# A six-layer local-attention transformer: feed-forward weights asked for behind the token shift, and gates placed one or two slots on

**Profile.** One profiled execution on the slowest core, in us unless ns is written; L12 is line 12 of the kernel. 1 busy time (PEld: TensorE's weight loads), 2 busy tenths in 40 slices (PEclk: granted clock), 3 DMA queues, 4 the chain that ended last, 5 costly groups with the idle time before them and its releaser, 6 DMA issues.

```text
span 1731.2 us, 77366 instructions
## 1 busy us (share of the span) xinstructions
PE 1604.9 (93%) x30202; PEld 1142.8 (66%) x30202; DVE 1418.7 (82%) x2865; ACT 1366.8 (79%) x4765; POOL 1301.3 (75%) x1071
## 2 busy tenths in 40 slices
PE   5689999999899999999999999999899999999997
PEld 4566666666666676666666666766666666666665
DVE  7887887887888888879878788888788788887864
ACT  3387887977878878779788788788797887887873
POOL 2498877788688788787887787887778877867760
PEclk9799999999999999999999999999999999999999
DMA  4122222232222222322222222223222222222221
GB/s 113 33 71 55 62 68 51 62 76 53 70 56 64 57 68 64 74 50 63 64 55 70 66 65 57 56 63 77 59 65 62 58 48 67 59 56 55 53 50 38
DMA packets 205145, 106.13 MB, mean 61 GB/s; under 512 B 33910, under 2 KB 202356, under 8 KB 204788
## 3 DMA queue, kind: packets, MB, share of 16 engines
q1 hardware_dynamic: 202676, 100.14, 23.9%
q10 hardware_dynamic: 2112, 1.05, 0.2%
HBM read 18.38 MB, written 1.05 MB: 11 GB/s over the span
## 4 chain that ended last, share of the span: by engine, by line
PE 64%; ACT 12%; issue 9%; DVE 7%; SPq 4%; POOL 3%; DMA 1%; ACTq 0%; DVEq 0%; POOLq 0%
PE ps L1539 18%; PE ps L1420 10%; PE ps L1551 7%; PE ps L1469 7%; PE ps L1389 5%; PE ps L1591 4%; PE ps L1456 4%; PE ps L1570 4%; ACT q_buf L771 2%; ACT L745 2%; ACT L744 2%; SPq L406 2%; PE ps L1380 2%; PE ps L1559 1%; ACT q_buf L738 1%
## 5 line engine op out<-in xcount | busy, mean ns | idle before, releaser
L576 POOL TENSOR_TENSOR inv_norm<-norm_floored,minus_half 128x16 f32<-128x16 f32 x192 | 557.0, 2901 | 201.5 <-DVE norm_floored L1056 201.4
L771 ACT ACTIVATE q_buf<-ps,neg_max 128x64 f32<-128x64 f32 x1536 | 464.7, 324 | 56.3 <-DVE neg_max L1016 53.9
L585 POOL TENSOR_TENSOR rotated<-rotated,inv_norm 128x512 f32<-128x512 f32 x384 | 400.9, 1044 | 10.7
L771 ACT ACTIVATION_READ_ACCUMULATOR q_buf<-ps,neg_max 128x1 f32 x1536 | 331.4, 216 | 0.0
L1539 PE MATMUL ps<-wqkv_high,shifted_low 128*128 128x512 f32 x576 | 314.1, 545 | 11.7 <-DVE rotated L1076 9.8
L1038 DVE TENSOR_TENSOR sin_part<-ps,rot 128x512 f32<-128x512 f32 x384 | 262.4, 683 | 58.4 <-ACT squares L803 57.9
L566 POOL TENSOR_TENSOR probs<-q_buf,inv_sum 128x512 f32<-128x512 f32 x192 | 200.5, 1044 | 134.2 <-DVE inv_sum L1022 134.1
L803 ACT ACTIVATE squares<-ps 128x512 f32<-128x512 f32 x384 | 237.7, 619 | 45.7 <-PE ps L1539 30.4
L1469 PEld LDWEIGHTS ps<-const,rotated 128*128 128x128 f32 x1536 | 189.6, 141 | 122.1 <-issue 78.9
L1067 DVE TENSOR_TENSOR ps<-ps,rot 128x512 f32<-128x512 f32 x384 | 264.8, 690 | 0.0
L1076 DVE TENSOR_TENSOR rotated<-ps,sin_part 128x512 f32<-128x512 f32 x384 | 263.1, 685 | 0.2
(11 more groups left out here) (180 smaller groups left out, 2727.0 us busy)
## 6 DMA issues: line engine op xcount, KB each, us to landing
v_moved<-v_tokens SPq DMA_DIRECT2D x768, 64.0 KB, 2.1
v_moved<-v_tokens SPq DMA_DIRECT2D x764, 32.0 KB, 1.9
wqkv_raw<-in_L_ffn_Wqkv_dram SPq DMA_DIRECT2D x48, 192.0 KB, 2.6
wo_sb<-in_L_ffn_Wo_dram SPq DMA_DIRECT2D x6, 512.0 KB, 4.9
shifted<-stream SPq DMA_DIRECT2D x24, 128.0 KB, 2.3
shifted<-stream SPq DMA_DIRECT2D x24, 127.8 KB, 2.4
w_sb<-in_L_ffn_W_dram SPq DMA_DIRECT2D x6, 341.0 KB
x_tok<-in_x_dram ACTq DMA_DIRECT2D x4, 256.0 KB, 5.1
```

The source lines that it names most:

```text
L576: pool.tensor_tensor(inv_norm[:, n, :], norm2_floored[:, n, :], minus_half[:, :], ALU.pow).then_inc(inv_norm_ready, 1)
L585: pool.tensor_tensor(rotated[:, cs, :].rearrange("p (h d) -> p h d", h=8), rotated[:, cs, :].rearrange("p (h d) -> p h d", h=8), inv_norm[ ...
L771: last = act.activation(exps[:, s, j, :], ps[:, scores_bank(s), j * KT:(j + 1) * KT], ACT.Exp, bias=neg_max[:, s % 2, j:j + 1], accum_out= ...
```

**Old kernel.**

| | before |
|---|---|
| median of 3 runs | 1738.31 us (1736.56 to 1738.88) |
| profiled execution | 1732.97 us, span 1731.2 us |
| TensorE (PE) busy | 1604.9 us, 93% |
| VectorE (DVE) busy | 1418.7 us, 82% |
| ScalarE (ACT) busy | 1366.8 us, 79% |
| GpSimd (POOL) busy | 1301.3 us, 75% |
| mean granted clock of TensorE | 0.992 |
| stretch 200 to 1600 us: PE busy | 1333.59 of 1400.00 us |
| chain that ended last | PE 64%, ACT 12%, issue 9%, DVE 7%, SPq 4%, POOL 3% |

**Computes.**

```python
for i in range(DEPTH):                                  # 6; x is (4, 512, 128)
    x = attn_layer(shift_tokens(x), Wqkv[i], q_scale[i], k_scale[i], Wo[i]) + x
    x = ffn_layer(shift_tokens(x), ln_g[i], ln_b[i], W1[i], b1[i], W2[i], b2[i]) + x

def shift_tokens(t):                                    # half of the channels come from the token before
    a, s = jnp.split(t, 2, -1)
    s = jnp.pad(s, ((0, 0), (1, 0), (0, 0)))[:, :-1]
    return jnp.concatenate([a, s], -1)

def attn_layer(x, Wqkv, qs, ksc, Wo):                   # 16 heads of 64, windows of 32 tokens
    q, k, v = jnp.split(x @ Wqkv, 3, -1)
    ...
    q, k = l2norm(q) * qs, l2norm(k) * ksc
    ...                                                 # rotary turn of q and k, with a scale by position
    return local_attention(q, k, v).reshape(b, n, INNER) @ Wo

def ffn_layer(x, g, bln, W1, b1, W2, b2):
    mu = x.mean(-1, keepdims=True)
    var = ((x - mu) ** 2).mean(-1, keepdims=True)
    xn = (x - mu) / jnp.sqrt(var + 1e-05) * g + bln
    a, gate = jnp.split(xn @ W1 + b1, 2, -1)            # 341 channels each
    return a * jax.nn.gelu(gate, approximate=False) @ W2 + b2
```

**Patch.** On SyncE, the 13 transfers of a layer's feed-forward weights move from slot (2, 1) to slot (2, 3), that is from ahead of the token shift of the next turn, at (2, 2), to behind it. On TensorE, gate piece 1 moves from (0, 1) to the start of (0, 2) and piece 2 from (0, 2) to the end of (0, 3). On VectorE, piece 0 is taken out in (0, 1) instead of at the end of (0, 0), piece 1 in (0, 3) ahead of the norm sums instead of at the end of (0, 1), and piece 2 stays in (0, 3), behind piece 1. On GpSimd, the second split of the next layer's projection weights goes ahead of the scaled chunk of (2, 3). The order of a few steps that fall in different slots, or in the last turn only, is changed too.

```diff
--- before.py
+++ after.py
@@ -459,7 +459,7 @@
                         if (u, s) == (3, 0) and i == 0 and 0 < nominal < TURNS:
                             sp.wait_ge(wo_ready, BATCHES * layer)
                             load_wo(layer)
-                        if (u, s) == (2, 1) and i == 1 and 1 < nominal < TURNS:
+                        if (u, s) == (2, 3) and i == 1 and 1 < nominal < TURNS:
                             sp.wait_ge(stream_ready, BATCHES * (layer + 1))
                             load_ff(layer)
 
@@ -613,6 +613,8 @@
 
             def odd_slot(it, nominal, u, s, K):
 
+                if (u, s) == (2, 3):
+                    next_weights_low(it, nominal, 1)
                 if s == 1:
                     next_low(it, nominal, u)
                 if (u, s) == (2, 1):
@@ -620,8 +622,6 @@
                 if (u, s) == (1, 3):
                     next_tables(it, nominal)
                 normed_chunk(it, nominal, u, s, K)
-                if (u, s) == (2, 3):
-                    next_weights_low(it, nominal, 1)
 
             def slot(it, nominal, u, s):
 
@@ -1126,27 +1126,29 @@
                 cosine_product(it, nominal, u, s, K)
                 norm_floor(it, nominal, u, s, K)
                 rotary_sum(it, nominal, u, s, K)
-                if t2 is not None and (u, s) == (0, 0):
-                    gate(t2, 0)
                 if t1 is not None and (u, s) == (3, 0):
                     block_input(t1)
                 if t1 is not None and (u, s) == (3, 2):
                     inverse_std(t1, 0)
-                if t2 is not None and (u, s) == (2, 0) and nominal < TURNS:
-                    block_output(t2)
                 if (nominal, u, s) == (TURNS, 1, 2):
                     tail(0)
                 if (nominal, u, s) == (TURNS, 2, 0):
                     last_input(0)
+                if t2 is not None and (u, s) == (2, 0) and nominal < TURNS:
+                    block_output(t2)
 
             def odd_slot(it, nominal, u, s, K, t1, t2):
 
                 largest(it, nominal, u, s, K)
                 if t2 is not None and (u, s) == (1, 1):
                     hidden(t2, 1)
+                if t2 is not None and (u, s) == (0, 1):
+                    gate(t2, 0)
                 sine_products(it, nominal, u, s, K)
                 if t1 is not None and (u, s) == (3, 3):
                     inverse_std(t1, 1)
+                if t2 is not None and (u, s) == (0, 3):
+                    gate(t2, 1)
                 norm_sums(it, nominal, u, s, K)
                 if t1 is not None and (u, s) == (3, 3):
                     inverse_std(t1, 2)
@@ -1160,12 +1162,10 @@
                 if t1 is not None and (u, s) == (3, 3):
                     scaled_input(t1)
                 inverse_sums(it, nominal, u, s, K)
-                if t2 is not None and (u, s) == (0, 1):
-                    gate(t2, 1)
-                rotary_sum(it, nominal, u, s, K)
                 if (nominal, u, s) == (TURNS, 2, 1):
                     tail(1)
                     last_centre(0)
+                rotary_sum(it, nominal, u, s, K)
 
             def slot(it, nominal, u, s):
 
@@ -1481,9 +1481,9 @@
                     variance(t1)
                 if t2 is not None and (u, s) == (2, 0) and nominal < TURNS:
                     second_product(t2)
+                if t2 is not None and (u, s) == (0, 2):
+                    gate(t2, 1)
                 project_values(it, nominal, u, s)
-                if t2 is not None and (u, s) == (0, 2):
-                    gate(t2, 2)
                 project_chunk(it, nominal, u, s, K)
                 if t1 is not None and (u, s) == (2, 2):
                     output_product(t1, 0)
@@ -1504,9 +1504,9 @@
                 if t1 is not None and (u, s) == (3, 1):
                     mean(t1)
                 project_chunk(it, nominal, u, s, K)
-                if t2 is not None and (u, s) == (0, 1):
-                    gate(t2, 1)
                 turn_chunk(it, nominal, u, s, K)
+                if t2 is not None and (u, s) == (0, 3):
+                    gate(t2, 2)
                 if (nominal, u, s) == (TURNS, 1, 1):
                     tail(0)
                 if (nominal, u, s) == (TURNS, 1, 3):
```

**Forecast.** TensorE bounds the kernel, so only waits before its instructions can move the time: about 9 us less from the loads and about 11 us less from the gates give 1718 us, range 1704 to 1734 us.

**After the run.** New time over old: 0.982, so faster.

The changed kernel takes 1706.01 us (median of 4 runs, 1705.53 to 1708.09), the kernel before 1737.43 us (4 runs): 31.4 us less, a ratio of 0.982 with a 95% interval of 0.9802 to 0.9838. The forecast was 1718 us, with 1704 to 1734 us as its range.

A forecast was written before the change was run, and what follows sets the result against it.

The forecast's parts named there:

- The weight loads: Five turns, ScalarE before the shifted tokens: weights issued behind the shift end TensorE's wait, five times 1.8 us, about 9 us less.
- The gates: Every turn, around Gelu: ScalarE reaches Gelu 0.5 to 1 us sooner, 23 times 0.5 us, about 11 us less.
- the third gate: VectorE, behind TensorE's step ending (0, 3): taken out some 1.3 us later, still ahead of Gelu, using up 0.82 us idle.
- the 1.0 us wait for the first hidden piece: TensorE, once a turn after Gelu, 22.6 us in all: mostly stays.
- the 0.7 us wait: TensorE, most turns, for ScalarE's copy of the probabilities after Gelu, within a row of 19.5 us: mostly goes.
- GpSimd: The move on GpSimd in (2, 3) changes nothing that TensorE waits for.
- The way to the other side: Late third gate starts Gelu 0.7 us later in 23 turns, less 9 us: about 1745 us; chance of slower 0.09.

The follow-up runs named there:

- the first trace: Kernel before with only gate piece 0 on VectorE moved from the end of (0, 0) into (0, 1), behind the maxima: 1736.86 us, ratio 1.0005.

**Why the prediction was right, and where its sizes were off.**

**The main cause.** The kernel became 31.4 us faster (1737.43 to 1706.01 us) because two delays of ScalarE no longer reach TensorE, which bounds the kernel; removed one at a time in runs of their own they gave 22.9 us. In every turn ScalarE now comes through Gelu sooner, so TensorE no longer waits some 0.7 us for the copy of the probabilities behind it: 19.5 us of this wait before, 1.2 us after. Some 4 us of that are not won, as idle time without a cause in the profile grew in front of the same products from 10.3 to 14.4 us. With the whole change but the weight loads the kernel took 0.9917 (0.9893 to 0.9941) of its time. In five turns ScalarE no longer waits up to 6.3 us for the shifted tokens behind thirteen weight transfers: with this move alone it took 0.9951 (0.9933 to 0.9969), and the turns concerned went from 69.56 to 67.28 us.

**What bounds, and where time could come from.** The forecast took TensorE as the bound and only its waits as time to be had. That held in the main: over 21 turns its idle time fell by 20.1 us and its busy time by 3.1 us. In the whole execution 5.2 of 27.5 us are busy time (1604.9 to 1599.7 us), though its work is the same. By a page of the Trainium skill (TensorE: Matmul & The Clock Gate, "What's actually happening") the clock has two states, 1.2 and 2.4 GHz. The rows agree: the lowest granted clock of any 3 us stretch is 0.50.

**The weight loads.** Forecast: the tokens no longer wait behind the weights, five times 1.8 us, 9 us. The mechanism was right: with this move alone the saving by the ratio is 8.5 us, and by the turns it is 5 x 2.3 us. The 1.8 us were read from one turn; over the five turns TensorE's waits of that kind in the kernel before were 6.3 us and five times 0.66 us, 9.6 us. That the weights would still land in time held too: after the change they are all asked for by 435.63 us, and the step that needs them starts at 441.50 us without a wait. What the forecast did not have is the clock. With the loads ahead of the shift and only the first gate piece moved on VectorE, TensorE's waits of 1.78 and 0.67 us in such a turn were followed by 6 us at 0.50 to 0.58 of the clock in one trace, and four turns of five there took 70.91 to 73.20 us. The kernel before had waits of 1.82 and 0.66 us in the same place with no fall, so what sets a fall off is open. The profiled execution of the kernel before has no such fall in its five turns with loads, but it lies 4.5 us under the median of its kernel (1732.97 against 1737.43 us), so a sum made from it alone was short. The clock does go with the time from run to run: of 13 runs of the kernel before on one chip, the five with a mean granted clock of 0.990 or more took 1728.65 to 1734.25 us, and the six with 0.986 or less took 1734.44 to 1741.06 us. That falls in the turns with loads make this difference is not shown, as only profiled executions have a timeline, and these also have falls in their first 100 us.

**The gates.** Forecast: Gelu 0.5 to 1 us sooner, the third gate some 1.3 us later but still ahead of Gelu, the 1.0 us wait for the first hidden piece left and the 0.7 us wait gone. Counted from ScalarE's copy of the normed input in (0, 0), Gelu came 0.73 us sooner and the third gate 1.47 us later, the first wait went from 22.6 to 22.4 us and the second from 19.5 to 1.2 us. An added ScalarE copy of 0.6 us behind Gelu brought the second wait back, with 16.6 us, and the kernel to 1715.04 us. That shows this path for somewhat over half of what the gates give in an ordinary turn (0.33 of 0.56 us); the rest is not tested. The term that was off is the size: 0.5 us a turn, 11 us, though the wait that was to go had 0.7 us. Ordinary turns fell from 67.45 to 66.72 us with all of the change but the loads, 23 x 0.73 = 17 us (14.4 us by the measured ratio).

**The sum.** Forecast: 9 and 11 us, 20 us less. The parts measured 8.5 and 14.4 us on one chip, 22.9 us, and the change, measured apart, 31.4 us. The time fell within the range, but 8.5 us of the gain are in neither part as measured, and their cause stays open. The change was not run beside the parts, where the kernel before itself was 7 us faster (1730.26 us).

**Which move does it.** The forecast put the earlier Gelu down to gates leaving (0, 0) and (0, 1) together, and that was right, but neither is enough. Taking piece 0 out of (0, 0) alone changed nothing (1.0005 of the time before), and Gelu started 15.40 us behind the normed input, against 15.42 us before and 14.70 us after the change (medians of 23 turns). With piece 0 put back into the changed kernel Gelu started after 15.28 us, and the turn had 67.12 us instead of 66.7 to 66.8 us (67.37 us with the loads moved alone), as TensorE, now early at the scores of (0, 2), waited 15.8 us in all for ScalarE's copy of the outputs; in the whole change this wait has 2.5 us. The gate product that leaves (0, 1) lets the scores come early, and the gate step that leaves (0, 0) lets ScalarE have their bank free in time.

**GpSimd.** Forecast: nothing. With its old order in the changed kernel the ratio to the kernel before was 0.9819, against 0.982.

**The way to the other side.** The forecast's strongest way to a slower kernel was priced at 1745 us, for a third gate so late that Gelu starts 0.7 us later. It did not happen, since the gate ends 0.34 us ahead of the start of Gelu (857.46 + 0.75 against 858.55 us) in the turn read, and Gelu's table is loaded meanwhile, from 857.26 us on. A page of the Trainium skill (ScalarE: Activation LUTs, "What ACT_TABLE_LOAD costs") gives about 1283 ns for the load and 1380 ns of drain with it. The load agrees, with 1.28 us; here Gelu starts 1.29 us after the load has begun, and the copy ahead of the load ends at 857.24 us (856.66 + 0.58), so no such drain is seen on either side of it.

**What to carry to other kernels.**

Where the bound engine waits behind a long step of another one, look two or three steps upstream for what holds that step up: here one elementwise step of 0.74 us a slot too early on VectorE and gate products a slot too early on TensorE cost 0.6 to 0.7 us a turn. The first was worth nothing to move alone, the products without it 0.25 us (67.37 to 67.12 us), and both together 0.56 us (67.37 to 66.81 us). In a queue that issues in order, put the transfer that is needed first ahead of bulk that has slack, and count the issuing time of the bulk and not only its bytes (10 us here for thirteen transfers). Time saved at a wait of the matmul engine may be more than the wait, since the clock can fall behind it, as it did in four turns of one trace here.

**What the runs showed of the hardware that was not expected.**

- Two short waits of TensorE, 1.78 and 0.67 us with 1.1 us of work between them, were followed by a granted clock of 0.78, 0.50 and 0.58 in stretches of 3 us, though TensorE was busy all through the last two of them. Yet in the kernel before, 1.82 and 0.66 us in the same place left it at 1.00, and in the first trace 1.01 and 0.67 us had a fall to 0.70 behind them: the lengths of these two waits alone do not tell whether the clock falls, and what does was not found.
- Issuing a small transfer can hold the queue of SyncE for long. Of the 10.0 us from 421.26 to 431.26 us, 4.47 us went into two bias loads of 113 rows and one element each, while two of 114 rows took 0.70 us. Whether the row count or the transfers ahead of them make this was not tried.
